# Attention by queries instead of by keys, with fewer NF4 planes beside it and more beside QKV and the FFN

**Profiler page.** How to read it: one execution, slowest core, us unless ns; L and a number is a source line. 1 busy time by engine, 2 the same in 40 slices (tenths; PEclk the granted TensorE clock), 3 DMA queues, 4 the chain that set the end, 5 groups by cost and what they waited for, 6 DMA issues and landing times.

```text
span 1080.4 us, 21936 instructions; the slowest of 8 cores (1069.6 to 1080.4 us)
## 1 busy us (share of the span) xinstructions
PE 953.6 (88%) x8545; PEld 691.1 (64%) x8576; DVE 783.9 (73%) x1174; ACT 771.1 (71%) x914; POOL 246.5 (23%) x368
## 2 busy tenths in 40 slices
PE   2779999999994699899899887928999999989995
PEld 2668887676773255555455454616888888877774
DVE  8867756566665588788789774896786787776734
ACT  3546567676687199979889887847877897867731
POOL 2212222222113122222223221341222222222100
PEclk9889999999998599899899887968999999999998
DMA  7625544656677957737745325427655565634440
GB/s 223 181 62 139 150 120 139 195 156 195 180 211 159 228 154 174 169 99 158 155 113 160 99 59 157 156 59 237 184 182 156 172 194 168 195 120 150 143 137 39
DMA packets 75143, 165.51 MB, mean 153 GB/s; under 512 B 7776, under 2 KB 29984, under 8 KB 75040
## 3 DMA queue, kind: packets, MB, share of 16 engines
q1 hardware_dynamic: 75040, 164.11, 54.5%
HBM read 113.22 MB, written 50.86 MB: 152 GB/s over the span
## 4 chain that ended last, share of the span: by engine, by line
PE 73%; DVE 12%; issue 5%; ACT 4%; DMA 3%; another core or an unknown queue 1%; POOL 1%; DVEq 0%; SPq 0%; ACTq 0%; POOLq 0%
PE psum L950 34%; PE psum L541 18%; PE psum L945 7%; PE psum L1058 5%; DVE nf_dve_plane L515 4%; PE psum L1036 4%; DMA w_raw<-in_wqkv 2%; PE psum L1072 2%; PE psum L1011 2%; DVE neg_max L1313 2%; ACT nf_act_plane L505 1%; PE psum L1020 1%; DVE stats_parts L374 1%; ACT weighted L1177 1%
## 5 line engine op out<-in xcount | busy, mean ns | idle before, releaser
L505 ACT ACTIVATE nf_act_plane<-nf_raw,bounds 128x1024 fp8e4<-128x1024 f32 x528 | 575.0, 1146 | 140.1 <-PE psum L541 134.8
L515 DVE TENSOR_SCALAR nf_dve_plane<-nf_raw 128x1024 f16<-128x1024 f32 x462 | 326.1, 743 | 0.7 <-POOL nf_raw L471 0.7
L471 POOL TENSOR_TENSOR nf_raw<-nf_raw,nf_inv 128x1024 f32<-128x1024 f32 x66 | 126.3, 1913 | 673.9 <-DVE nf_inv L465 673.8
L541 PE MATMUL psum<-nf_act_plane,steps 64*64 64x512 f16 x2112 | 215.9, 399 | 9.1 <-ACT nf_act_plane L505 4.6
L541 PE MATMUL psum<-nf_dve_plane,steps 64*64 64x512 f16 x1848 | 189.2, 399 | 0.7 <-DVE nf_dve_plane L515 0.6
L556 DVE SCALAR_TENSOR_TENSOR nf_dq<-psum,nf_top_turned 128x1024 f32<-128x1024 f32 x66 | 79.5, 1205 | 98.5 <-PE psum L541 98.3
L1379 DVE TENSOR_TENSOR f_lo<-psum,f_hi 128x1024 fp32r<-128x1024 f32 x66 | 80.4, 1218 | 52.6 <-ACT f_hi L1201 52.6
L484 POOL TENSOR_SCALAR nf_top_turned<-nf_top 64x8 f32<-64x8 f32 x264 | 100.6, 381 | 32.6 <-POOL nf_raw L471 13.9
L541 PEld LDWEIGHTS psum<-nf_act_plane,steps 64*64 64x64 f16 x2112 | 64.3, 111 | 67.1 <-issue 18.1
L1201 ACT ACTIVATE f_hi<-psum 128x1024 fp32r<-128x1024 f32 x66 | 67.2, 1017 | 52.5 <-PE psum L945 52.5
L1313 DVE TENSOR_REDUCE neg_max<-psum 128x1 f32<-128x512 f32 x96 | 64.5, 677 | 53.4 <-remote 33.5
(11 more groups left out here) (104 smaller groups left out, 1604.3 us busy)
## 6 DMA issues: line engine op xcount, KB each, us to landing
nf_raw<-in_w SPq DMA_DIRECT2D x66, 512.0 KB, 5.0
dq_dram<-nf_dq SPq DMA_DIRECT2D x132, 256.0 KB, 3.4
back<-dq_dram SPq DMA_DIRECT2D x66, 512.0 KB, 4.3
w_raw<-in_wqkv SPq DMA_DIRECT2D x24, 512.0 KB, 6.3
ks<-k_hi_dram SPq DMA_DIRECT2D x16, 512.0 KB
rows<-in_x SPq DMA_DIRECT2D x8, 512.0 KB, 6.0
v_dram<-v_part SPq DMA_DIRECT2D x16, 256.0 KB, 3.6
k_hi_dram<-k_hi SPq DMA_DIRECT2D x8, 512.0 KB, 3.0
```

Source lines behind the costliest of these rows:

```text
L471: self.nc.gpsimd.tensor_tensor(blocks, blocks, self.inv[:, s, :].unsqueeze(2).broadcast_to([P, NB, QB]), ALU.mult).then_inc(self.scaled, 1)
L505: self.nc.scalar.activation(signs, self.raw[:, n % self.RAW, :], ACT.Sign, bias=self.bounds[:, b:b + 1], scale=-UNTIE if b < ZERO else UNT ...
L515: self.nc.vector.tensor_scalar(self.dve_plane[:, q % self.BY_DVE, :], self.raw[:, n % self.RAW, :], BOUNDS[b], STEP_VALUE[b], ALU.is_le if ...
L541: op = self.nc.tensor.matmul(self.psum[self.half(c), self.BANK + r, :], self.steps[self.half(r), self.bound(*at), :], plane[self.half(r), ...
```

**Timings so far.**

| | before |
|---|---|
| median of 3 runs | 1082.06 us (1079.12 to 1083.63) |
| the profiled execution: its time, its span | 1082.48 us, 1080.4 us (core 6, the slowest; the cores lie between 1069.6 and 1080.4) |
| busy in that span | TensorE 953.6 us (88%), VectorE 783.9 (73%), ScalarE 771.1 (71%), GpSimd 246.5 (23%) |
| chain that ended last | TensorE 73%, VectorE 12%, issue 5%, ScalarE 4%, DMA 3% |

**Computes.**

```python
# x: (2, 1024, 1024) float32; 32 heads of 32; FFN width 2752
x = x + _layernorm(_L0_attn_ref(_layernorm(x, axis=-1), w_qkv, b_qkv, w_out, b_out), axis=-1)
x = x + _layernorm(_L0_ffn_ref(_layernorm(x, axis=-1), w1, w2, w3), axis=-1)

def _L0_attn_ref(x, w_qkv, b_qkv, w_out, b_out):
    ...
    scores = jnp.einsum('bqhd,bkhd->bhqk', q, k) * scale
    positions = jnp.arange(1 - S, 1, dtype=jnp.float32)
    alibi = slopes[:, None] * positions[None, :]
    scores = scores + alibi[None, :, None, :]
    causal = jnp.arange(S)[:, None] >= jnp.arange(S)[None, :]
    scores = jnp.where(causal[None, None, :, :], scores, jnp.float32(-1000000000.0))
    attn = jax.nn.softmax(scores, axis=-1)
    out = jnp.einsum('bhqk,bkhd->bqhd', attn, v).reshape(B, S, D)
    return jnp.einsum('bsd,od->bso', out, w_out) + b_out

def nf4_quant_dequant(w):      # applied to w1, w2, w3, in blocks of 64
    absmax = jnp.max(jnp.abs(flat), axis=1, keepdims=True)
    normalized = flat / jnp.where(absmax == 0, 1.0, absmax)
    bounds = (NF4_CODE[:-1] + NF4_CODE[1:]) * 0.5
    idx = jnp.searchsorted(bounds, normalized)
    return (NF4_CODE[idx] * absmax).reshape(shape)

h = jax.nn.silu(x @ dq1.T) * (x @ dq2.T);  out = h @ dq3.T
```

**Patch.** Attention is computed by heads, with the 256 queries on the partitions in two tiles `o` of 128. `scores` makes one 512-column product for the first tile and two for the second (three PSUM banks). `peak`, on VectorE, adds the mask, writes the negated scores to SBUF and gives the row maximum in the same instruction. `exp`, on ScalarE, works in place and gives the row sums. The result is turned for the value product: three pieces of 512 columns, four transposes each, through two PSUM banks; VectorE copies pieces 0 and 2 out and ScalarE piece 1. `values` takes four heads at once, and after it small products spread the inverse sums over rows. The second computation of the scores, the mask products, the turned maxima and the block of ones are gone; the heads have two slots instead of three. The new weights put about 150 plane pieces beside norm and QKV (96 before), 26 beside attention (115), 27 beside the output stage (21) and 131 beside the FFN (102).

```diff
-WEIGHT = {"heads": 0.0, "ones": 10.0, "ln_turn": 1.0, "v": 2.6, "k": 2.6, "q": 2.6, "max": 0.56, "max_turn": 0.6,
-          "scores": 0.56, "values": 0.72, "out_products": 2.6, "out_sums": 4.0, "out_norm": 4.0, "x2_turn": 3.0,
+WEIGHT = {"ln_turn": 1.0, "v": 3.2, "k": 3.2, "q": 3.2, "heads": 0.0, "first_heads": 8.0, "scores": 0.3, "prob_turn": 0.2,
+          "values": 0.6, "out_products": 2.6, "out_sums": 4.0, "out_norm": 4.0, "x2_turn": 3.0,
           "turn": 0.9, "gate_up": 2.6, "down": 1.3}
...
-    for s in range(len(steps) + 2):
-        g, r = divmod(s, per)
...
-        if s < len(steps):
-            add("scores", *steps[s])
...
-        if 1 <= s <= len(steps):
-            add("exp", *steps[s - 1])
-        if g + 1 < HG:
-            if 1 <= r <= MAX_UNITS:
...
-        if s >= 2 and r != 1:
-            add("values", *steps[s - 2])
...
+    for g in range(HEAD_SLOTS):
+        add("heads", g)
+        add("values_in", g)
+    add("first_heads")
+
+
+    def turned(m, pieces):
+        for x in pieces:
+            add("prob_turn", m, x)
+        for x in pieces:
+            add("prob_out", m, x)
+
+
+    for m in range(HEADS + 2):
+        g, i = divmod(m, G4)
+        if m < HEADS:
+            add("scores", m)
+            add("peak", m)
+        if 0 < m <= HEADS:
+            turned(m - 1, (0, 1))
+        if m < HEADS:
+            add("exp", m)
+        if 0 < m <= HEADS:
+            turned(m - 1, (2,))
+        if g > 0 and i == 0:
+            add("inverse", g - 1)
+            if g + 1 < HG:
+                add("heads", g + 1)
+        if g > 0 and i == 1:
+            add("values", g - 1)
+            if g + 1 < HG:
+                add("values_in", g + 1)
+        if 0 < g < HG and i == 2:
+            for e in ("inverse_out", "finish", "att_hi", "att_lo"):
+                add(e, g - 1)
+    add("scores_done")
...
         sem = lambda n: ctx.enter_context(nc.semaphore(n))
 
@@ -706,11 +688,11 @@
         with ExitStack() as part:
             sb = tensors(part)
             att_hi, att_lo = sb("att_hi", [P, HG, OWN], F32R), sb("att_lo", [P, HG, OWN], F32R)
-            probs = sb("probs", [P, 4, 2, OWN], F32)
-            neg_max = sb("neg_max", [P, G4, 3], F32)
-
-            v_ones = sb("v_ones", [P, 2, TT, 2 * P], F32)
-            sums, inv_sum, weighted = (sb(n, [P, OWN], F32) for n in ("sums", "inv_sum", "weighted"))
+            probs = sb("probs", [P, PROBS, UNIT * CH], F32)
...
+        TAKER = "DAD"
+
+        def taken(m, x, e):
+
+            return m * TAKER.count(e) + TAKER[:x + 1].count(e)
+
+        def wait_taken(eng, m, x):
+            e = TAKER[x]
+            wait(eng, prob_out[e], taken(m, x, e))
...
+                        g, i = divmod(m, G4)
+                        s = g % HEAD_SLOTS
+                        if i == 0:
                             pe.wait_ge(heads_in[s], HEAD_LOADS * (g // HEAD_SLOTS + 1))
 
                             if g == 0:
-                                masks.wait_made(pe)
                                 for unit in range(UNITS - PAIRS_QKV, UNITS):
                                     freed(pe, unit)
-                            else:
-                                pe.wait_ge(max_placed, g)
...
-                                              ks[0:SUM_ROWS, s, i, keys * CH:(keys + 1) * CH], start=True, stop=not masked)
-                        if masked:
-                            op = nc.tensor.matmul(max_bank(n), k.ident16[:, :], k.mask_q[:, :], start=False, stop=True)
-                        op.then_inc(max_summed, 1)
-                    elif e == "max_turn":
+                        for o in range(OT):
+
+                            wait(pe, masked, OT * (m - 1) + o + 1)
+                            for keys in range(o + 1):
+                                op = nc.tensor.matmul(k.psum[:, SCORES + o + keys, :], qs[0:SUM_ROWS, s, i, o * P:(o + 1) * P],
+                                                      ks[0:SUM_ROWS, s, i, keys * CH:(keys + 1) * CH], start=True, stop=True)
+                            op.then_inc(scored, 1)
+                    elif e == "prob_turn":
+                        m, x = at
+                        n = UNIT * m + x
+                        pe.wait_ge(exped, OT * m + min(x, 1) + 1)
+
+                        if n >= TURN_BANKS:
+                            wait_taken(pe, *divmod(n - TURN_BANKS, UNIT))
+                        for b in range(KEY_TILES):
+                            op = nc.tensor.transpose(k.psum[:, TURN_BANK + n % TURN_BANKS, b * P:(b + 1) * P],
+                                                     probs[:, m % PROBS, x * CH + b * P:x * CH + (b + 1) * P], k.ident[:, :])
+                        op.then_inc(prob_turned, 1)
+                    elif e == "values":
...
-                        for j in range(2):
-                            i = 2 * h + j
-                            nc.tensor.matmul(bank[:, j, :], ks[0:ALL_ROWS, s, i, t * P:(t + 1) * P], qs[0:ALL_ROWS, s, i, :],
-                                             start=j == 0, stop=False)
-                        for j in range(2):
-                            op = nc.tensor.matmul(bank[:, j, skip:skip + BLOCK], k.ident16[:, :],
-                                                  k.mask_k[:, t % (RANGE // P), :], start=False, stop=j == 1)
-                        op.then_inc(scored, 1)
...
-
-                            op = nc.tensor.matmul(k.psum[j * 2 * HD:(j + 1) * 2 * HD, OUT, h * OWN + skip:(h + 1) * OWN], lhs,
-                                                  probs[:, n % 4, j, skip:OWN], start=(t == 0 and h == 0),
-                                                  stop=(t == TT - 1 and h == 1))
+                        pe.wait_ge(v_in[g % 2], 16 * (g // 2 + 1))
+                        for taker in "AD":
+                            pe.wait_ge(prob_out[taker], taken(G4 * g + G4 - 1, UNIT - 1, taker))
+
+                        wait(pe, att_ready, g)
+                        for t in range(TT):
+                            first, count = (0, 2) if t < KEY_TILES else (1, 1)
+                            for i in range(G4):
+                                rows_of = slice(i * HD, (i + 1) * HD)
+                                op = nc.tensor.matmul(k.psum[rows_of, OUT, first * P:OWN], v_in_use[:, g % 2, t, rows_of],
+                                                      key_block((G4 * g + i) % TURNED, t, first, count),
+                                                      start=t == 0, stop=t == TT - 1)
                         op.then_inc(used, 1)
+                        pe.wait_ge(inv_ready, g + 1)
+                        for o in range(OT):
+                            for i in range(G4):
+
+                                op = nc.tensor.matmul(k.psum[i * HD:(i + 1) * HD, OUT, OWN + o * P:OWN + (o + 1) * P],
+                                                      inv_sum[:, g % 2, i, o:o + 1].broadcast_to([P, HD]), k.ident[:, :],
+                                                      start=o == 0, stop=o == OT - 1)
+                        op.then_inc(inv_turned, 1)
...
+                    elif e == "exp":
+                        m = at[0]
+                        s = m % PROBS
+                        for o in range(OT):
+                            act.wait_ge(masked, OT * m + o + 1)
+
+                            wait(act, inv_ready, m // G4 - 1)
+                            part = probs[:, s, o * CH:(2 * o + 1) * CH]
+                            nc.scalar.activation(part, part, ACT.Exp, bias=neg_max[:, s, o:o + 1], scale=-1.0,
+                                                 accum_out=sums[:, m // G4 % 2, m % G4, o:o + 1]).then_inc(exped, 1)
...
+                        act.wait_ge(inv_turned, g + 1)
+                        nc.scalar.activation(inv_rows[:, :], k.psum[:, OUT, OWN:2 * OWN], ACT.Copy).then_inc(inv_out, 1)
+                    elif e == "prob_out" and TAKER[at[1]] == "A":
+                        m, x = at
+                        n = UNIT * m + x
+                        act.wait_ge(prob_turned, n + 1)
+
+                        wait(act, used, (m - TURNED) // G4 + 1)
+                        nc.scalar.activation(probs_t[:, m % TURNED, x * CH:(x + 1) * CH],
+                                             k.psum[:, TURN_BANK + n % TURN_BANKS, :], ACT.Copy).then_inc(prob_out["A"], 1)
...
+                    elif e == "peak":
+                        m = at[0]
+                        s = m % PROBS
+
+                        wait(dve, prob_turned, UNIT * (m - PROBS + 1))
+                        for o in range(OT):
+                            dve.wait_ge(scored, OT * m + o + 1)
+                            columns = (o + 1) * CH
+                            V.tensor_tensor_reduce(probs[:, s, o * CH:o * CH + columns],
+                                                   k.psum[:, SCORES + o:SCORES + 2 * o + 1, :].rearrange("p b c -> p (b c)"),
```

(92 more changed lines are left out.)

141 lines of the change are left out of this document (24 added, 117 removed).

**Outcome.** The kernel now needs 3.0% less time.

The changed kernel takes 1049.26 us (median; 1080.88 us for the kernel before on the same chip), a ratio of 0.970, 95% interval 0.9675 to 0.9722. The forecast was 1073 us: right in direction and inside its range, but it gave the change a gain of 9 us, and the gain measures 32 us. One of the four executions of the changed kernel, at 1115.83 us, fell in the slower state of the chip, with the cores of one die at a lower clock, and stands outside the ratio.

What follows compares the result with a forecast made beforehand. TensorE was taken to bound the kernel where the change acts. Attention -90 us and QKV +45, FFN +32, output stage +4 (together +81) summed to -9 us: 1073 us, range 1035 to 1112 us.

Steps and rivals of the forecast that it cites:

- attention by queries saves 55 us of its work: Attention: 128 score steps, about 195 us of TensorE, become about 140 us for 32 heads, saving 55 us of TensorE.
- Moving planes saves nothing by itself: Plane pieces leaving attention: three planes cost 0.65 us of TensorE anywhere, so moving them alone gains nothing.
- attention -90 us in the forecast: Attention stage: 318 us before, 228 us after (208 us of loop and 20 us to start), so -90 us.
- The length of the new loop: Attention loop by queries: 26 us for each four heads, 208 us in all.
- 20 us for its start: Start of the new attention stage, ahead of its loop: 20 us on top of 208 us.
- the step to 26 us: New attention loop: from 3.7 us or more a head and value products of 4 to 9 us, 26 us per four heads.
- the old stage: Attention in the kernel before: taken as 318 us, from 345 to 663 us.
- The FFN: +32 forecast: FFN with 29 more plane pieces: 19 us of TensorE, with stalls added +32 us.
- QKV: +45 forecast: QKV with 54 more plane pieces: 35 us of TensorE, with stalls added +45 us.
- The output stage: +4: Output stage with 6 more plane pieces: +4 us, stalls included.
- The feared outcome: ScalarE and VectorE pace QKV and FFN, 20 us more each; TensorE's clock falls in attention: 1110 us; chance of slower 0.35.
- What paces the new loop: New attention loop: scores, peak on VectorE (1.9 us), a copy and a transpose, 3.7 us or more a head.

**Why the forecast had the direction and missed the size.**

The kernel became faster by 32 us, 3.0%, because attention with the queries on the partitions and 26 plane pieces beside it took 224.0 us, where attention with the keys on the partitions and 114 pieces beside it had taken 328.6 (a piece is three of the comparison planes of the NF4 rounding), while the pieces that left cost 72.8 us elsewhere (49.2 in norm and QKV, 23.6 behind attention). It took both parts: with the planes moved and attention left by keys the kernel took 1127.79 us, with attention by queries and the planes left where they were 1082.33 us. The combinations, as ratios to before, and their stages in us (halfway has 67 pieces in attention, planes moved 26, the other two 112 and 114):

| kernel | ratio | to the last Q | attention | behind it |
|---|---|---|---|---|
| keys, planes in attention (before) | 1 | 334.7 | 328.6 | 417.1 |
| keys, planes moved | 1.046 | 386.3 | 297.3 | 442.7 |
| queries, planes in attention | 1.0005 | 329.9 | 336.0 | 412.8 |
| queries, planes halfway | 0.971 | 349.8 | 277.6 | 421.3 |
| queries, planes moved (the change) | 0.970 | 383.9 | 224.0 | 440.7 |

The forecast's sum was -9 us and the measured one is -32. Of the 23 us between them, 14.6 are in attention and 8.2 in the stages around it; the first two points are on the reasons, the next two on the terms.

Point by point:

- The forecast's reason was that TensorE bounds the kernel where the change acts and that attention by queries saves 55 us of its work. The work did shrink (TensorE's busy time fell by 62.6 us in the span), but as a reason for the gain this step failed. With attention by queries and the planes left where they were, TensorE had the same smaller work and the kernel took 1082.33 us, not less than before: TensorE no longer bounded the loop, with VectorE and ScalarE busy for 268 and 263 us of 319.6 and TensorE's transposes waiting 91.9 us for VectorE's copies out of PSUM. Peaks, copies and exponentials want the same two engines as the planes do.
- "Moving planes saves nothing by itself" holds for attention by keys, where moving them alone made the kernel 46 us slower, though 36 of these were the clock (last point). It does not hold for attention by queries: there a piece of three planes costs 1.30 us in attention. Elsewhere the first 45 cost 0.63 us each (about TensorE's own 0.645 us, seen in the trace as three starts 0.215 us apart), and the next 41 cost 1.30 us each. VectorE and ScalarE are by then busy for 79% and 82% of QKV; that this fullness doubles the price is likely, but no run shows it by itself. The gain comes from moving pieces to where TensorE is the limit and the others have time. The last 41 of them bought nothing: with 67 pieces in attention instead of 26 the kernel takes 1050.21 us.
- The size: attention -90 us in the forecast, -104.6 measured. The length of the new loop was right (208 us forecast, 207.6 measured), and 20 us for its start was near (16.4). That the loop came so close is partly luck: four heads at 3.7 us and value products of 4 to 9 us are 19 to 24 us a group, and the step to 26 us for what stands between was not worked out. The mis-sized term is the old stage: it was counted from 345 us, when the heads' loads were already under way, and the new one's start was counted again in full; the stage begins at 334.7 us, with the last piece of Q, and that is 10.3 of the 14.6 us; the shorter start is 3.6 more.
- The FFN: +32 forecast, +22.6 measured (13.2 in gate and up, 9.4 in down), close to the 19 us of TensorE's share alone. I had added stalls because ScalarE and VectorE come near TensorE's load; TensorE was busy for all of the 232.2 us of gate and up, so no stall shows there; the 9.4 us of down were not taken apart. QKV: +45 forecast, +49.2 measured. The output stage: +4, and 1.0 measured. The three together were 8.2 us too dear.
- The feared outcome, 1110 us by slower stages and a falling clock, did not come, though its second half was there: the loop's granted clock fell from 0.93 to 0.81, inside a loop whose length had been estimated right as a whole.
- What paces the new loop was named in the forecast (peak, copy, transpose, at 3.7 us a head or more; the trace shows 3.85 where no plane stands between) and then not followed to its end. A good part of it is the place of one copy: with VectorE copying piece 0 ahead of the next peak instead of behind it, and nothing else changed, the kernel took 1029.0 us; with ScalarE taking that piece and piece 2, 1024.38 us, but there VectorE also had 20 us less to do. So 20 us of the changed kernel's time are that order, beyond what it had gained.
- Why attention by keys loses when the planes leave it: TensorE's clock. The loop's mean was 0.75 without the planes and 0.93 with them. It is not that the planes had filled TensorE's idle times: the same wait, for ScalarE's first exponentials of a group, comes to 18.8 us without them and to 13.4 us with them, with single ones of 2.7 us in both. But after a 2.7 us one that ended at 449.2 us the kernel before was back at full clock by 456.7 us, with plane matmuls from 452.8 us on. With the planes moved, after one that ended at 458.0 us, the clock stayed at half until 477.7 us, and the next plane matmuls had begun at 476.1 us; after one that ended at 627.3 us, with no planes near, it stayed there until 658.6 us. That the planes' matmuls bring the clock back is read from this order in the traces; no run puts them to the test alone. What the low clock costs is shown: 84 matmuls that nobody reads, put into the idle times, raised the loop's clock to 0.94 and gave back 36 us (1127.79 to 1091.73 us). What is left is 1.1% over before. In the stages of the two profiled executions, 88 pieces moved (with the 84 matmuls added) saved 69.2 us in attention (328.6 to 259.4) and cost 75.9 us elsewhere. The Trainium skill, "TensorE: Matmul & The Clock Gate", Part 1, says that the clock is set by how busy the engine has been recently. By that rule work put into an idle time can pay for itself, and the two runs agree with it there (0.75 and 0.94). The profile's busy share alone does not follow it: from 458 to 476 us TensorE was shown busy throughout and stayed at half clock.

What was not separated: how much of the changed kernel's own loop the clock of 0.81 costs, and how much of the loop with queries and all planes (319.6 us) is the order of the copies and how much the load of VectorE and ScalarE.

**What to carry to other kernels.**

A stage's limit and the limit of the background work beside it have to be read together: a form of attention that frees TensorE but loads VectorE and ScalarE is worth nothing (1.0005) until background work of those two engines moves away, and then 3%; try the middle first, since the price of moved work can rise as its new place fills up (here from 0.63 to 1.30 us a piece). When a loop shows idle time on every engine, look in the timeline for an instruction that others wait for and that stands in its queue behind something that could go later; here that was worth 20 us, two thirds of the whole change. Background matmuls may be what brings TensorE's clock back after an idle time, so look at the granted clock of a stage before taking them out.

**What the runs showed of the hardware.**

- In the kernel by keys with the planes moved, after an idle time of 2.69 us that ended at 458.0 us, TensorE's granted clock was 0.50 from 458 to 476 us although the engine was busy for all of it. In the kernel before, after one of 2.68 us that ended at 449.2 us, it was 1.00 from 457 us on; there plane matmuls (64x512, f16) had run from 452.8 us. With twelve 128x512 bf16 matmuls in each such idle time the loop's clock was 0.94 instead of 0.75.
- Value products of 32 output rows each, four of which go to four different parts of the output's partitions, are cheap: a group's 64 matmuls in the trace (half with 256 columns, half with 128, float32) took 4.07 us from the first to the start of what follows, 64 ns each. The Trainium skill, "TensorE: Matmul & The Clock Gate", Why this matters for your kernels, says that such products run at the same time when each goes to its own group of 32 columns. The trace agrees. In gate and up, at full clock, products of 256 columns over the whole array start 0.12 us apart one after the other, which is an estimated 89 ns for the mean of 192 columns here. These took 64 ns each, although the clock was 0.50 for the first 3 of the 4.07 us. This is the timeline's line of one group, what comes behind it, the first 3 us, and two starts in gate and up:

```profile
502.04 4.25 PE L1017 MATMUL psum<-probs_t,v_in_use 128*32 128x256 f32 x64
506.11 0.61 PE L1025 MATMUL psum<-ident,inv_sum 128*32 128x128 f32 x16
...
502.00:505.00 3.00, 3.00 (x29) 1.39 (x32) 1.89 (x3) 1.01 (x1) 0.00 (x0) 0.50 0.03 8
...
700.01 0.28 PE L934 MATMUL psum<-x2t_hi,f_hi 128*128 128x256 f32 x1
700.13 0.28 PE L934 MATMUL psum<-x2t_lo,f_hi 128*128 128x256 f32 x1
```
